# Rounding the gate and up weights in PSUM with TensorE, VectorE and ScalarE, and the multiplication by the powers on GpSimd

### What does this kernel compute?

```python
def _quantize_elem(x, ebits, mfrac, max_norm):
    ax = jnp.abs(x)
    priv = jnp.floor(jnp.log2(jnp.where(ax == 0, 1.0, ax)))
    priv = jnp.maximum(priv, float(-2 ** (ebits - 1) + 2))
    scale = jnp.exp2(priv - mfrac)
    q = jnp.round(x / scale) * scale
    return jnp.clip(q, -max_norm, max_norm)

def _quantize_mx(x, ebits, mfrac, emax_elem, max_norm):      # blocks of 32 along the last axis
    xb = x.reshape(shp[:-1] + (shp[-1] // BLOCK, BLOCK))
    amax = jnp.max(jnp.abs(xb), axis=-1, keepdims=True)
    sexp = jnp.clip(jnp.floor(jnp.log2(jnp.where(amax == 0, 1.0, amax))) - emax_elem, -127., 127.)
    scale = jnp.exp2(sexp)
    return (_quantize_elem(xb / scale, ebits, mfrac, max_norm) * scale).reshape(shp)
...
_q_act = lambda x: _quantize_mx(x, 2, 3.0, 2.0, 7.5)
_q_w   = lambda w: _quantize_mx(w, 2, 1.0, 2.0, 6.0)
_mx_linear = lambda x, w: jnp.einsum('bsh,oh->bso', _q_act(x), _q_w(w))
...
gate = _mx_linear(x, w_gate)        # w_gate, w_up: 2048 x 512; w_down: 512 x 2048
up = _mx_linear(x, w_up)
return _mx_linear(jax.nn.silu(gate) * up, w_down)
```

### What does the change do?

The rounding constant of each value used to be made of its magnitude: ScalarE took magnitudes times 2^22, TensorE copied them to PSUM, and VectorE made a sum out of them and then a difference, each over 128 x 1024 values. Now ScalarE squares the scaled value to an 8-bit float, TensorE multiplies it by 2^20 into PSUM, VectorE adds a base and the value in place in PSUM, TensorE adds the square times -2^20 to the same PSUM tile, and ScalarE takes the base off as it copies the tile out. VectorE clips in SBUF, one step later. GpSimd multiplies the clipped tile by the powers, which it reads spread over the blocks; ScalarE no longer writes them out. The powers have 6 buffers in place of 4. TensorE no longer waits in each step for the multiplied tile of the step before.

```diff
 # GpSimd
+                def scale_back_rows(j):
+                    pool.wait_ge(S["wclip_ready"], j + 1)
+                    if j >= 2:
+                        until_turned(pool, j - 2)
+                    pool.tensor_tensor(in_blocks(flat(w_q[:, j % 2])), in_blocks(flat(w_grid[:, j % 2])),
+                                       spread(w_pow[:, j % POWERS], NB), ALU.mult).then_inc(S["wgrid_scaled"], 1)
                 for j in range(STEPS):
                     if j + 2 < STEPS:
                         scaled_rows(j + 2)
+                    if j:
+                        scale_back_rows(j - 1)
                     attend(j)
+                scale_back_rows(STEPS - 1)
 # VectorE
+                def add_anchor(j):
+                    anchor = flat(where(label))
+                    until_filled(dve, label)
+                    dve.scalar_tensor_tensor(out=anchor, in0=anchor, scalar=W_BASE, in1=flat(w_y[:, j % 2]),
+                                             op0=ALU.add, op1=ALU.add).then_inc(S["wtotal_ready"], 1)
+                def clip_rows(j):
+                    until_freed(dve, ("rounding", j))
+                    dve.tensor_scalar(grid, grid, W_MAX, -W_MAX, ALU.min, ALU.max).then_inc(S["wclip_ready"], 1)
...
-                    sum_done = count(dve.scalar_tensor_tensor(out=total, in0=magnitude, scalar=W_FLOOR, in1=total,
-                                                              op0=ALU.max, op1=ALU.add))
+                    add_anchor(j)
...
+                    if j:
+                        clip_rows(j - 1)
+                    if later:
+                        inverse(j + 2, pow_done)
...
-                    free(dve.scalar_tensor_tensor(out=grid, in0=magnitude, scalar=W_FLOOR, in1=total,
-                                                  op0=ALU.max, op1=ALU.subtract, reverse1=True), ("magnitudes", j))
-                    dve.tensor_scalar(grid, grid, W_MAX, -W_MAX, ALU.min, ALU.max).then_inc(S["wclip_ready"], 1)
-                    dve.tensor_tensor(flat(w_q[:, j % 2]), grid, w_back[:, j % 2],
-                                      ALU.mult).then_inc(S["wgrid_scaled"], 1)
 # ScalarE
-                    act.activation(flat(w_abs[:, j % 2]), flat(w_y[:, j % 2]), ACT.Abs,
-                                   scale=W_STEP).then_inc(S["wabs_ready"], 1)
+                    act.activation(flat(w_square[:, j % 2]), flat(w_y[:, j % 2]), ACT.Square,
+                                   scale=W_BEND, saturate=False).then_inc(S["wsquare_ready"], 1)
-                    act.copy(in_blocks(w_back[:, j % 2]), spread(w_pow[:, j % SCALES], NB)).then_inc(S["wback_ready"], 1)
+                    act.wait_ge(S["wrounded_ready"], j + 1)
+                    free(act.add(flat(w_grid[:, j % 2]), flat(where(label)), -W_BASE), label)
 # TensorE
-                        last = pe.matmul(where(label)[:, m, :], ident_b[:], w_abs[:, j % 2, m, :], start=True, stop=True)
+                        last = pe.matmul(where(label)[:, m, :], raise_b[:], w_square[:, j % 2, m, :],
+                                         start=True, stop=True)
+                def take_anchors_off(j):
+                    pe.wait_ge(S["wtotal_ready"], j + 1)
+                    for m in range(2):
+                        last = pe.matmul(where(label)[:, m, :], lower_b[:], w_square[:, j % 2, m, :],
+                                         start=False, stop=True, skip_group_check=True)
+                    last.then_inc(S["wrounded_ready"], 1)
...
+                    take_anchors_off(j)
-                    if 0 < j < STEPS - 1:
-                        pe.wait_ge(S["wgrid_scaled"], j)
```

More of the change, by code:

```diff
@@ L60 @@
 W_MAX = 1.5
+W_BEND = 1.633
+W_UNIT = 2.0 ** 20
+W_BASE = 1.25 * 2.0 ** 20
 STEPS = 16
@@ L65 @@
 SCALES = 4
+POWERS = 6
 D_AHEAD = 2
@@ L111, in psum_plan @@
     for j in range(STEPS):
-        plan["AB"[j % 2]].append(("magnitudes", j))
+        plan["AB"[j % 2]].append(("rounding", j))
         for label in self_attention_products(j, T):
@@ L198, in decoder_layer @@
         ident_b = sb("ident_b", [P, P], BF16)
+        raise_b = sb("raise_b", [P, P], BF16)
+        lower_b = sb("lower_b", [P, P], BF16)
         causal_b = sb("causal_b", [P, P], BF16)
@@ L247, in decoder_layer @@
         qk_sb = {name: sb(f"{name}_sb", [P, OC, N]) for name in ("q", "k")}
-        w_raw, w_y, w_abs, w_grid, w_q, w_top, w_pow, w_r, w_back = before(
-            ("w_raw", [P, RAW, 2, D], F32), ("w_y", [P, 2, 2, D], F32), ("w_abs", [P, 2, 2, D], BF16),
+        w_raw, w_y, w_square, w_grid, w_q, w_top, w_pow, w_r = before(
+            ("w_raw", [P, RAW, 2, D], F32), ("w_y", [P, 2, 2, D], F32), ("w_square", [P, 2, 2, D], FP8),
             ("w_grid", [P, 2, 2, D], BF16), ("w_q", [P, 2, 2, D], BF16),
-            ("w_top", [P, SCALES, NB], F32), ("w_pow", [P, SCALES, NB], F32), ("w_r", [P, SCALES, NB], F32),
-            ("w_back", [P, 2, 2 * D], BF16))
+            ("w_top", [P, SCALES, NB], F32), ("w_pow", [P, POWERS, NB], F32), ("w_r", [P, SCALES, NB], F32))
         wd_sb = sb("wd_sb", [P, IC, D], BF16)
@@ L303, in decoder_layer @@
             "xn1_ready", "x1_ready", "xn2_ready",
-            "w_chain", "wr_ready", "wy_ready", "wabs_ready", "wclip_ready", "wback_ready", "wgrid_scaled", "w_turned0", "w_turned1",
+            "w_chain", "wr_ready", "wy_ready", "wsquare_ready", "wtotal_ready", "wrounded_ready", "wclip_ready", "wgrid_scaled", "w_turned0", "w_turned1",
             "dr_ready", "dy_ready", "dabs_ready", "dround_ready", "dclip_ready", "dq_ready", "d_turned0", "d_turned1",
@@ L517, in _ @@
                 link(pool.memset(ones[:], 1.0))
-                for one in (ident, ident_b):
+                for one, value in ((ident, 1.0), (ident_b, 1.0), (raise_b, W_UNIT), (lower_b, -W_UNIT)):
                     link(pool.memset(one[:], 0.0))
-                    link(pool.affine_select(out=one[:], in_=one[:], compare_op=ALU.not_equal, fill=1.0,
+                    link(pool.affine_select(out=one[:], in_=one[:], compare_op=ALU.not_equal, fill=value,
                                             base=0, pattern=[[-1, P]], channel_multiplier=1))
@@ L531, in scaled_rows @@
                     if j >= 2:
-                        pool.wait_ge(S["wclip_ready"], j - 1)
+                        pool.wait_ge(S["wtotal_ready"], j - 1)
                     pool.tensor_tensor(in_blocks(flat(w_y[:, j % 2])), in_blocks(flat(w_raw[:, j % RAW])),
                                        spread(w_r[:, j % SCALES], NB), ALU.mult).then_inc(S["wy_ready"], 1)
+                def scale_back_rows(j):
[4 more added lines that the diff above has]
+                                       spread(w_pow[:, j % POWERS], NB), ALU.mult).then_inc(S["wgrid_scaled"], 1)
                 def attend(j):
@@ L644, in powers @@
                     dve.wait_ge(S["w_chain"], done)
-                    return count(dve.tensor_scalar(w_pow[:, j % SCALES].bitcast(I32), w_top[:, j % SCALES].bitcast(I32),
+                    if j >= POWERS:
+                        dve.wait_ge(S["wgrid_scaled"], j - POWERS + 1)
+                    return count(dve.tensor_scalar(w_pow[:, j % POWERS].bitcast(I32), w_top[:, j % SCALES].bitcast(I32),
                                                    EXPONENT, None, ALU.bitwise_and))
@@ L649, in inverse @@
                     dve.wait_ge(S["w_chain"], done)
-                    dve.tensor_scalar(w_r[:, j % SCALES].bitcast(I32), w_pow[:, j % SCALES].bitcast(I32), -1.0,
+                    dve.tensor_scalar(w_r[:, j % SCALES].bitcast(I32), w_pow[:, j % POWERS].bitcast(I32), -1.0,
                                       inverse_bits(0), ALU.mult, ALU.add).then_inc(S["wr_ready"], 1)
@@ L831, in _ @@
                     inverse(j, powers(j, block_maxima(j)))
+                def add_anchor(j):
+                    label = ("rounding", j)
+                    anchor = flat(where(label))
[3 more added lines that the diff above has]
+                def clip_rows(j):
+                    grid = flat(w_grid[:, j % 2])
+                    until_freed(dve, ("rounding", j))
+                    dve.tensor_scalar(grid, grid, W_MAX, -W_MAX, ALU.min, ALU.max).then_inc(S["wclip_ready"], 1)
                 top_done = None
@@ L850, in _ @@
                         maxima(0, 0)
+                    if j:
+                        clip_rows(j - 1)
+                    if later:
+                        inverse(j + 2, pow_done)
+                    else:
+                        inverse_down(j + 2 - STEPS, down_pow)
                     t = j // PARTS - 1
@@ L882, in _ @@
                     attend(j)
+                clip_rows(STEPS - 1)
                 maxima(0, 1)
@@ L937, in _, with squares, take_rounded @@
             def _(act):
-                def magnitudes(j):
+                def squares(j):
                     act.wait_ge(S["wy_ready"], j + 1)
                     if j >= 2:
-                        until_filled(act, ("magnitudes", j - 2))
```

(38 more changed lines are left out.)

14 lines of the change are left out of this document (removed).

### What did one profiled run look like?

One profiled execution on the slowest core, in us unless ns is written; L12 is line 12 of the kernel. 1 busy time (PEld: TensorE's weight loads), 2 busy tenths in 40 slices (PEclk: granted clock), 3 DMA queues, 4 the chain that ended last, 5 costly groups with the idle time before them and its releaser, 6 DMA issues.

```text
span 261.8 us, 4722 instructions; the slowest of 8 cores (258.3 to 261.8 us)
## 1 busy us (share of the span) xinstructions
PE 209.3 (80%) x1592; PEld 116.1 (44%) x1592; DVE 222.7 (85%) x447; ACT 142.7 (55%) x335; POOL 136.7 (52%) x136
## 2 busy tenths in 40 slices
PE   0156959793898789889889898999889799698964
PEld 0034526452365664545545553454444344244431
DVE  3599999999889998699999977879858999989671
ACT  1547639483485653677777776767531334134330
POOL 3633353527254241344754656486452879867740
PEclk9999995897579999999999999999999999799987
DMA  6999919283649225664224322201100000101003
GB/s 159 309 312 262 203 41 204 47 208 106 162 91 217 56 56 46 197 134 107 68 63 98 83 65 63 60 20 23 40 3 20 1 1 3 40 0 39 2 3 80
DMA packets 41239, 24.16 MB, mean 92 GB/s; under 512 B 26624, under 2 KB 34816, under 8 KB 41216
## 3 DMA queue, kind: packets, MB, share of 16 engines
q1 hardware_dynamic: 41136, 23.73, 39.4%
q10 hardware_dynamic: 80, 0.13, 0.1%
HBM read 16.52 MB, written 1.05 MB: 67 GB/s over the span
## 4 chain that ended last, share of the span: by engine, by line
DVE 43%; PE 22%; issue 11%; POOL 10%; ACT 8%; DMA 3%; SPq 1%; POOLq 1%; DVEq 0%; ACTq 0%
POOL w_y L534 4%; DVE w_grid L856 4%; PE psum L1221 4%; DVE nmx L720 4%; DVE w_y L843 4%; PE psum L1278 4%; DVE top L769 3%; PE psum L1239 3%; DVE w_top L640 3%; DMA x_in<-in_x_dram 3%; DVE w_q L868 3%; DVE stats L407 2%; DVE pt L732 2%; POOL iq L578 2%; ACT p L1010 2%
## 5 line engine op out<-in xcount | busy, mean ns | idle before, releaser
L534 POOL TENSOR_TENSOR w_y<-w_raw,w_r 128x1024 f32<-128x1024 f32 x16 | 30.6, 1912 | 28.7 <-DVE w_r L650 28.7
L1010 ACT ACTIVATE p<-psum,nmx 128x512 f32<-128x512 f32 (+3 forms) x64 | 33.3, 529 | 14.2 <-DVE nmx L720 14.2
L720 DVE TENSOR_REDUCE nmx<-psum 128x2 f32<-128x1024 f32 (+3 forms) x32 | 26.1, 817 | 10.2 <-PE psum L1225 10.2
L945 ACT ACTIVATE w_abs<-w_y 128x1024 bf16<-128x1024 f32 x16 | 16.9, 1056 | 31.7 <-POOL w_y L534 31.7
L1300 PE MATMUL psum<-w_gu,xq_t 128*128 128x512 bf16 x128 | 31.0, 388 | 0.8 <-ACT xq_t L1052 0.8
L1202 PE MATMUL psum<-w_abs,ident_b 128*128 128x512 bf16 x32 | 13.4, 511 | 22.7 <-ACT w_abs L945 22.7
L562 POOL TENSOR_SCALAR d_grid<-d_grid 128x512 bf16<-128x512 bf16 x16 | 9.8, 612 | 36.3 <-DVE d_grid L711 36.3
L1239 PE MATMUL psum<-ident,p 128*128 128x128 f32 x160 | 23.5, 277 | 5.9 <-DVE pt L732 5.9
L1221 PE MATMUL psum<-k_sb,q_sb 32*128 32x512 f32 (+3 forms) x128 | 25.9, 480 | 0.3 <-DVE w_grid L856 0.3
L640 DVE TENSOR_REDUCE w_top<-w_raw 128x32 f32<-128x1024 f32 x16 | 19.4, 1214 | 4.5 <-DMA w_raw<-in_w_up_dram 4.5
L578 POOL TENSOR_TENSOR inter<-inter,rscale 128x512 f32<-128x512 f32 x15 | 17.2, 1147 | 11.0 <-DVE rscale L772 11.0
(11 more groups left out here) (101 smaller groups left out, 495.1 us busy)
## 6 DMA issues: line engine op xcount, KB each, us to landing
w_raw<-in_w_gate_dram SPq DMA_DIRECT2D x16, 256.0 KB, 3.2
w_raw<-in_w_up_dram SPq DMA_DIRECT2D x16, 256.0 KB, 4.4
d_raw<-in_w_down_dram SPq DMA_DIRECT2D x16, 256.0 KB, 3.1
x_in<-in_x_dram SPq DMA_DIRECT2D x4, 256.0 KB, 8.2
wq_sb<-in_wq_t_dram SPq DMA_DIRECT2D x1, 1024.0 KB, 12.1
wo_sb<-in_wo_t_dram SPq DMA_DIRECT2D x1, 1024.0 KB, 5.9
out_dram<-x_res SPq DMA_DIRECT2D x7, 128.0 KB, 2.3
wkv_sb<-in_wkv_t_dram SPq DMA_DIRECT2D x1, 512.0 KB, 9.2
```

Of the source, the lines that this page charges most:

```text
L534: pool.tensor_tensor(in_blocks(flat(w_y[:, j % 2])), in_blocks(flat(w_raw[:, j % RAW])), spread(w_r[:, j % SCALES], NB), ALU.mult).then_in ...
L720: dve.tensor_reduce(nmx2[:, u, 2 * pr:2 * pr + 2], where(label)[:, :, 0:(qt + 1) * P], AX_X, ALU.max, negate=True).then_inc(S["nmx_ready"], 1)
L1010: ins = act.activation(p2[:, (4 * u + hh) % P2_RING, 0:m], where(label)[:, hh % 2, 0:m], ACT.Exp, bias=nmx2[:, u, hh:hh + 1], accum_out=su ...
```

### How long did it take before?

| what | value |
|---|---|
| device time, median of 3 runs | 265.37 us (265.29 to 265.6) |
| span of the profiled execution, slowest core | 261.8 us (its cores: 258.3 to 261.8) |
| PE busy | 209.3 us (80%) |
| DVE busy | 222.7 us (85%) |
| ACT busy | 142.7 us (55%) |
| POOL busy | 136.7 us (52%) |

### What was expected?

VectorE was taken as the limit of the 16 weight steps; 5.5 us from seven steps and 0.7 from each of the first three made about 7.5 us off 265.4, so 258 us, 8 times in 10 between 251 and 265.

### Did it help?

New time over old: 1.0137, so slower.

The changed kernel took 268.19 us (median of 4 runs, 267.82 to 269.26); the kernel before, beside it, 265.42 us. The ratio is 1.0137, 95% interval 1.0089 to 1.0184: slower by 1.4%, where 258 us was forecast.

What follows compares the result with a forecast made beforehand.

Steps and rivals of the forecast that it cites:

- What bounds the middle steps: Weight steps, 31.01 to 75.33 us: VectorE is the limit; seven steps of 6.3 us fall to about 5.5, gaining 5.5 us.
- what leaves VectorE: Each weight step: second PSUM pass (1.22 us) and multiplication (0.69 us) leave VectorE, 1.9 us a step, 30 us over 16.
- GpSimd has the room: Weight steps: GpSimd's second multiplication takes 1.91 us, about 4.4 us a step in all; it waits 20.3 us for VectorE today.
- TensorE in the late steps: Late weight steps keep about 4.8 us, TensorE replacing VectorE as limit; matmuls fill about 4.2 us and get some 0.6 more.
- costs little: End of the loop: clip, multiplication and first down tile in sequence on GpSimd cost little, since VectorE has other work.
- The first steps: First three weight steps: each gives a gain of 0.7 us.
- The other side: Second PSUM-tile trip through TensorE, in-order waits, half clock: steps grow 0.2 us, loop end some, 269 us; chance of slower 0.18.

### Why was the prediction wrong?

**What bounds the middle steps.** The forecast had VectorE as the limit of the weight steps. That was right for the kernel before, whose VectorE was idle for only 2.4 of the 48.2 us of steps 4 to 12 (median core). That nearly every piece of the chain was VectorE's was misread: from 90 to 100 us over half of it is GpSimd's, ScalarE's and TensorE's, and from 52.90 to 72.84 us it has no piece of VectorE's. The wrong conclusion was that VectorE's part of a step would then shrink by what was taken off it.

**The step that failed: what leaves VectorE.** The forecast took 1.9 us a step off VectorE, 30 us in all, and kept every other VectorE operation at its length. The two operations did go, but the clip (128 x 1024) and the two power operations (w_pow and w_r, 128 x 32) grew from 0.43, 0.19 and 0.18 us to 0.86, 0.52 and 0.63 us, 18.9 us of waiting over the loop, and VectorE's busy time fell by 9.7 us instead of 30. Steps 4 to 8 took 26.2 us, against 24.2 before; the forecast was 22 (four steps of 5.5).

**The main cause.** VectorE's clip and its two power operations, which read and write SBUF alone, do not run beside a GpSimd pass: all 136 that began inside one ended with it. The change removed the PSUM pass of 1.22 us that stood beside GpSimd's scaling pass, put the clip in its place, and gave GpSimd a second pass of 1.97 us behind which w_r waits. The clip also stands right behind the next step's sum, where it waits for ScalarE's copy-out, the copy of the rounded tile from PSUM to SBUF. In steps 4 to 12 VectorE's own work fell from 45.3 to 30.6 us, but its waiting behind passes rose from 0.6 to 15.5 us and its idle time from 2.4 to 6.7 (6.2 of it for the copy-out), and the steps took 52.8 us in place of 48.2.

Two measurements carry this. With the change's operations in another order on VectorE, the three of them behind the moments and maxima, the kernel took 261.9 us (ratio 0.9866), 6.2 us less than the change. With GpSimd's second pass cut to a quarter it took 260.2 us (0.9794), with the whole trip through PSUM, TensorE and ScalarE in place. How much of the loss is the waiting behind passes and how much the wait for the copy-out stays open, as the new order shortens both. The second is real: with the rounding through PSUM but the multiplication back on VectorE, only 3.4 us of waiting behind passes were left in steps 4 to 12, VectorE was idle for 14.0 us instead, and the kernel took 269.4 us (1.0119).

**"GpSimd has the room."** The estimate of 1.91 us for the second pass was good (1.97), and GpSimd did have the time: in steps 4 to 12 it was busy 40.7 of 52.8 us, and with VectorE's operations in the other order it did the same passes in 45.0 us. The forecast looked only at the engine that got the work, not at the one that must stand aside for it. The trace of the kernel before had it: w_pow took 0.17 us alone and up to 0.98 us beside GpSimd, and VectorE's normalising of an input tile for the feed-forward block (128 x 512) 0.55 us alone and up to 1.27.

**TensorE in the late steps.** The forecast had steps of 4.8 us stay, with TensorE as the limit. Steps 10 to 15 did take 24.4 us in both kernels, but by luck: 10 to 12 grew by 1.2 us and 12 to 15 fell by 1.2. In steps 12 to 15 TensorE was busy 12.3 of 12.3 us, and they took 12.4 or 12.5 us also with the other order and with the short second pass; this fits TensorE as their limit. The pair of new matmuls costs 0.60 us at full clock and about 1.05 at half, 0.95 on average, as the forecast had it.

**The end of the loop "costs little".** From the last weight step's sum to the sixth maxima of the cross-attention it cost 2.5 us in the median of the cores and 4.0 on the slowest, about as much as the whole loss of 2.8 us. The rounding through PSUM does this: with GpSimd's multiplication alone the stretch took 16.0 us, near the 15.8 of before, with the rounding alone 18.0 or more. It has two parts. Four cores took 17.5 us in place of 15.8, with the granted clock at 1.00 in both kernels. The other four, the slowest among them, took 19.1 to 19.8, and on all four the granted clock was 0.72 from 108 to 114 us, where every core of the kernel before had 1.00. Putting the last clip but one ahead of the maxima left 16.7 to 17.4 us; which wait the first part is, and what lowered the clock, stays open.

**The first steps.** A gain of 0.7 us each for three was forecast. Four steps gained 4.5 us in the changed kernel's profiled execution, but only 2.2 in that of the kernel with the other order, which differs from it only from step 4 on, so the size is not firm.

**The other side.** The forecast's way to a slower kernel (269 us) was the second trip through TensorE at the half clock. The time was nearly right and the reason in part: the trip brought the idle time ahead of the clip (6.2 us in steps 4 to 12), and the slowest cores had the lower clock at the end of the loop. The larger term, 15.5 us of waiting behind GpSimd's passes, was not in it. Placed earlier in TensorE's and ScalarE's programs, the trip made steps 8 to 10 shorter (12.7 us, from 14.5) and steps 4 to 8 longer by 4.0 us.

### What carries over to other kernels?

Before work is given to GpSimd, list which VectorE operations will then begin beside its passes, and charge each small fast one with up to the length of a pass: here 0.17 us became 1.88. Lay VectorE's program so that operations which keep their length (from PSUM, reductions, moments) stand beside the passes and the small ones behind, and so that an operation on a tile that is still on its way through other engines comes as late as it can: the order alone was worth 6.2 us. And an operation that is taken away may have been the one that filled such a window.

### What did the runs show of the hardware?

The operations sort themselves by form. Beside a running GpSimd the sum out of PSUM stayed at 1.21 to 1.23 us, the block maxima at 1.16 to 1.22, the moments at 0.68 to 0.70 and the reciprocal at 0.34 to 0.36, while the clip went from 0.42 to 2.14, w_r from 0.17 to 1.89 and w_pow from 0.18 to 1.72. A scalar operation on a single column (128x1, behind the moments) kept its 0.15 us in all 96 cases, though some began inside a pass. The sum of a down tile, with both inputs in SBUF (0.68 us alone), went up to 1.46.

The Trainium skill, "SBUF — State Buffer", section "SBUF: two separate sides", states that VectorE and GpSimd share one pair of ports under an exclusive lock, taken by VectorE's two-port fast forms and by its operations with two SBUF inputs when GpSimd reads SBUF, and that the later one fully blocks. The trace agrees: the clip whose record began 0.08 us after the start of a pass ended 0.28 us after its end. The Trainium skill, "VectorE: DVE Perf Modes", section "The perf-mode tier table", gives `tensor_scalar` out of SBUF a fast form and `tensor_reduce` only the plain one; the clip, w_r and w_pow are of the first kind and waited, the block maxima are of the second and did not.

The waiting is inside the instruction's record, as busy time, and not in its idle column. The page's busy share of VectorE (80%) therefore reads as work where 18.9 us of it were waiting; the mean of a group against its shortest member gives it away (w_r: 0.628 against 0.17 us).

A wait taken from one operation went partly to the others: with w_r computed by a reciprocal, which did not wait, the clip took 1.4 us more over the loop (16 x 0.086) and w_pow 2.1 us more (15 x 0.139), and the ratio fell only from 1.0137 to 1.0108, with overlapping intervals.
